# Last feed-forward stage: the hidden rounding moved to GpSimd, the residual split between ScalarE and GpSimd

**Profiler page.** How to read it: one execution, slowest core, us unless ns; L and a number is a source line. 1 busy time by engine, 2 the same in 40 slices (tenths; PEclk the granted TensorE clock), 3 DMA queues, 4 the chain that set the end, 5 groups by cost and what they waited for, 6 DMA issues and landing times.

```text
span 748.1 us, 24163 instructions
## 1 busy us (share of the span) xinstructions
PE 697.4 (93%) x9203; PEld 577.1 (77%) x9208; DVE 564.8 (75%) x1653; ACT 410.0 (55%) x888; POOL 390.4 (52%) x474
## 2 busy tenths in 40 slices
PE   3599999999999999999999999999999999997675
PEld 2378888888888888888888878788888888884444
DVE  4666876876786786787687675777887878787897
ACT  2335445454544544545444444566666766766896
POOL 2654664574584474465456462556565646631532
PEclk9789999999999999999999999999999999998999
DMA  9300000000000000000000000000000000000111
GB/s 269 101 10 11 2 11 10 2 8 8 8 0 8 8 0 8 8 0 8 8 0 0 1 7 9 6 11 6 12 5 4 8 4 8 0 2 1 29 41 44
DMA packets 23519, 12.96 MB, mean 17 GB/s; under 512 B 6400, under 2 KB 22608, under 8 KB 23472
## 3 DMA queue, kind: packets, MB, share of 16 engines
q1 hardware_dynamic: 22656, 11.96, 5.9%
q10 hardware_dynamic: 816, 0.36, 0.2%
HBM read 10.21 MB, written 2.10 MB: 16 GB/s over the span
## 4 chain that ended last, share of the span: by engine, by line
PE 83%; DVE 7%; POOL 3%; issue 3%; ACT 2%; ACTq 0%; DVEq 0%; POOLq 0%
PE bank L979 9%; PE bank L995 9%; PE bank L1015 8%; PE bank L1607 5%; PE bank L983 5%; PE bank L911 5%; PE bank L932 4%; PE bank L1640 4%; PE bank L1006 4%; PE bank L912 3%; PE bank L913 3%; PE bank L948 2%; PE bank L1625 2%; PE bank L1583 2%; PE bank L957 2%
## 5 line engine op out<-in xcount | busy, mean ns | idle before, releaser
L571 POOL TENSOR_TENSOR a_turned<-a_turned,a_rope 128x512 f32<-128x512 f32 x64 | 81.9, 1279 | 180.4 <-DVE a_turned L656 180.4
L830 ACT ACTIVATE a_probs<-bank 77x512 f32<-77x512 f32 x128 | 71.0, 592 | 66.1 <-PE bank L983 65.2
L808 ACT COPY a_vs<-bank 77x512 f32<-77x512 f32 x64 | 37.4, 584 | 102.9 <-PE bank L913 102.9
L653 DVE TENSOR_TENSOR a_straight<-bank,a_rope 128x512 f32<-128x512 f32 x64 | 44.0, 688 | 61.4 <-PE bank L913 57.7
L572 POOL TENSOR_TENSOR a_qr<-a_straight,a_turned 128x512 f32<-128x512 f32 x64 | 82.4, 1287 | 5.0
L979 PE MATMUL bank<-a_qr,a_kr 64*77 64x128 f32 x1024 | 71.4, 279 | 2.1 <-ACT a_probs L830 0.3
L979 PEld LDWEIGHTS bank<-a_qr,a_kr 64*77 64x77 f32 x1024 | 56.5, 145 | 16.7 <-ACT a_fold L825 8.8
L995 PE MATMUL bank<-a_vs,a_probs 77*64 77x65 f32 x2048 | 67.8, 224 | 0.0
L995 PEld LDWEIGHTS bank<-a_vs,a_probs 77*64 77x64 f32 x2048 | 63.3, 139 | 3.9
L1015 PE MATMUL bank<-a_wo,a_oTn 128*128 128x128 f32 x512 | 64.0, 278 | 0.0
L699 DVE TENSOR_REDUCE a_am<-bank 128x6 bf16<-128x462 f32 (+1 forms) x96 | 50.3, 581 | 16.7 <-PE bank L957 16.7
(11 more groups left out here) (263 smaller groups left out, 1873.8 us busy)
## 6 DMA issues: line engine op xcount, KB each, us to landing
out<-x_all SPq DMA_DIRECT2D x16, 128.0 KB, 1.8
x_all<-in_x_dram SPq DMA_DIRECT2D x7, 256.0 KB, 5.8
a_ctx_in<-in_ctx SPq DMA_DIRECT2D x16, 77.0 KB
a_mask_in<-in_mask SPq DMA_DIRECT2D x16, 77.0 KB
a_wv<-in_ctx SPq DMA_DIRECT2D x16, 77.0 KB
a_wq<-in_Wq SPq DMA_DIRECT2D x1, 512.0 KB, 5.1
a_wk<-in_Wk SPq DMA_DIRECT2D x1, 512.0 KB, 6.6
a_wv<-in_Wv SPq DMA_DIRECT2D x1, 512.0 KB, 7.4
```

The source lines that it names most:

```text
L571: steps.link(nc.gpsimd.tensor_tensor(tv, tv, rope[:, 1:2, :].broadcast_to([128, 4, S]), ALU.mult))
L653: steps.did(nc.vector.tensor_tensor(straight[k % 3][:].rearrange("p (n s) -> p n s", s=S), pv.rearrange("p (n s) -> p n s", s=S), rope[:, ...
L830: nc.scalar.activation(probs[:, 4 * g:4 * g + 4, :], ps[ST_BANK[g]][0:KL, :].rearrange("p (h s) -> p h s", s=S), ACT.Exp).then_inc(s_free[ ...
```

**Starting point.**

| what | value |
| --- | --- |
| median of 3 executions | 750.26 us (749.95 to 751.04) |
| the profiled execution | 751.36 us |
| its span in the trace | 748.1 us |
| granted TensorE clock, mean of the span | 0.983 |
| TensorE, VectorE, ScalarE, GpSimd busy | 93%, 75%, 55%, 52% of the span |

**Task.**

```python
def _act_quant(x):
    scale = 127.0 / jnp.clip(jnp.max(jnp.abs(x), axis=-1, keepdims=True), 1e-05)
    xq = jnp.clip(jnp.round(x * scale), -128.0, 127.0) / scale
    return x + jax.lax.stop_gradient(xq - x)
def _bitlinear(x, w):
    return jnp.einsum('bsi,oi->bso', _act_quant(x), _weight_quant(w))
...
gate = jax.nn.silu(_bitlinear(x, w_gate))
up = _bitlinear(x, w_up)
return _bitlinear(gate * up, w_down)
...
x = x + _L1_ffn_ref(_layernorm(x, axis=-1), L1_ffn_w_gate, L1_ffn_w_up, L1_ffn_w_down)
```

**Change tried.** For the 14 units 0 to 13 the residual leaves VectorE. ScalarE reads each half of the last product out of its bank, scaled by `d_step`, into a new buffer `y` (`product_in`, two buffers), and GpSimd adds both halves to x in one operation (`add_rows`). ScalarE in turn gives up its half of the rounding: GpSimd rounds both halves. Units 14 and 15 keep VectorE's residual. `y_free` is replaced: TensorE's last product of units 1 to 14 waits for `y_in` (the bank was read), SyncE's stores of units 0 to 13 wait for `x_done` (GpSimd's addition), and the last units use `x_last`. VectorE's hidden product of half 0, too, now waits for GpSimd's rounding of the unit whose buffer it takes over. In ScalarE's iteration the order is Silu of u + 1, the reads of u - 1, the product of u - 2; in GpSimd's it is both roundings of u, `d_step` of u, the addition of u - 2.

```diff
--- before.py
+++ after.py
@@ -1771,11 +1771,13 @@
     d_step = [sb(f"d_step{i}", [S, 2], F32) for i in range(3)]
 
     dve_step, pool_step = sem("dve_step"), sem("pool_step")
-    ht_ready, d_ready = [sem(f"ht_ready{e}") for e in range(2)], sem("d_ready")
-
-    gate_full, up_full, silu_ready, h_free, hid_scaled, h_turned, hqT_ready, y_full, y_free = (
+    ht_ready, d_ready, y_in, x_done = [sem(f"ht_ready{e}") for e in range(2)], sem("d_ready"), sem("y_in"), sem("x_done")
+    x_last = sem("x_last")
+    y = [sb(f"y{i}", [S, 2, D], F32) for i in range(2)]
+
+    gate_full, up_full, silu_ready, h_free, hid_scaled, h_turned, hqT_ready, y_full = (
         sem(n) for n in ("gate_full", "up_full", "silu_ready", "h_free", "hid_scaled", "h_turned",
-                         "hqT_ready", "y_full", "y_free"))
+                         "hqT_ready", "y_full"))
     pX, pU, pG, pH, pY = bank[0], (bank[1], bank[4]), bank[2:4], bank[5:7], bank[7]
 
     def product(u, e):
@@ -1783,14 +1785,16 @@
         return pX[:, 0:D] if (u, e) == (UNITS - 1, 1) else pY[:, D * e:D * e + D]
 
     def sync(sp):
-        def store(u):
-
-            sp.wait_ge(y_free, 2 * u + 2)
+        def store(u, added, n):
+
+            sp.wait_ge(added, n)
             sp.dma_start(t["out"][bass.ds(2 * u, 2)].rearrange("b s d -> s b d"),
                          x[:, bass.ds(2 * u, 2), :]).then_inc(t["x_out"], 16)
 
-        with sp.Fori(0, UNITS) as u:
-            store(u)
+        with sp.Fori(0, UNITS - 2) as u:
+            store(u, x_done, u + 1)
+        for u in (UNITS - 2, UNITS - 1):
+            store(u, x_last, u - UNITS + 3)
         sp.wait_ge(t["x_out"], 16 * UNITS)
         yield
 
@@ -1801,8 +1805,14 @@
 
             if u > 0:
                 pool.wait_ge(h_turned, 2 * u)
-            nc.gpsimd.tensor_scalar(ht[:, 1, :], hid[h][:, 1, :], h_scale[h][:, 1:2], MAGIC, ALU.mult,
-                                    ALU.add).then_inc(ht_ready[1], 1)
+            for e in range(2):
+                nc.gpsimd.tensor_scalar(ht[:, e, :], hid[h][:, e, :], h_scale[h][:, e:e + 1], MAGIC, ALU.mult,
+                                        ALU.add).then_inc(ht_ready[e], 1)
+
+        def add_rows(u):
+            pool.wait_ge(y_in, u + 1)
+            rows = x[:, 2 * u:2 * u + 2, :]
+            nc.gpsimd.tensor_tensor(rows, rows, y[u % 2][:], ALU.add).then_inc(x_done, 1)
 
         def down_steps(u):
             h = u % 2
@@ -1826,6 +1836,8 @@
         for u in range(UNITS):
             round_hidden(u)
             down_steps(u)
+            if u > 1:
+                add_rows(u - 2)
             if u == 0:
                 round_rows(LAST - 1)
             if u == 1:
@@ -1842,8 +1854,8 @@
             h = u % 2
             dve.wait_ge(silu_ready, 2 * u + e + 1)
             dve.wait_ge(up_full, 2 * u + e + 1)
-            if u > 1 and e == 1:
-                dve.wait_ge(ht_ready[1], u - 1)
+            if u > 1:
+                dve.wait_ge(ht_ready[e], u - 1)
             nc.vector.scalar_tensor_tensor(hid[h][:, e, :], pU[e][:], u_step[:, 2 * u + e:2 * u + e + 1],
                                            silu[:, e, :], ALU.mult, ALU.mult).then_inc(h_free, 1)
 
@@ -1861,8 +1873,9 @@
             for e in range(2):
                 if e == 0 or u == UNITS - 1:
                     dve.wait_ge(y_full, 2 * u + (1 if u == UNITS - 1 else 2) + e)
-                nc.vector.scalar_tensor_tensor(x[:, 2 * u + e, :], product(u, e), d_step[u % 3][:, e:e + 1],
-                                               x[:, 2 * u + e, :], ALU.mult, ALU.add).then_inc(y_free, 1)
+                last = nc.vector.scalar_tensor_tensor(x[:, 2 * u + e, :], product(u, e), d_step[u % 3][:, e:e + 1],
+                                               x[:, 2 * u + e, :], ALU.mult, ALU.add)
+            last.then_inc(x_last, 1)
 
         dve.wait_ge(front.steps_ready, 1)
         hidden(0, 0)
@@ -1870,8 +1883,6 @@
         hidden(0, 1)
         for u in range(UNITS):
             hidden_steps(u)
-            if u > 1:
-                residual(u - 2)
             if u == 0:
                 front.row_steps(steps, LAST - 1)
                 dve.wait_ge(t["second_free"][1], 2 * B)
@@ -1903,13 +1914,14 @@
                 nc.scalar.activation(silu[:, e, :], pG[e][:], ACT.Silu,
                                      scale=g_step[:, 2 * u + e:2 * u + e + 1]).then_inc(silu_ready, 1)
 
-        def round_hidden(u):
-            h = u % 2
-            act.wait_ge(hid_scaled, u + 1)
-            if u > 0:
-                act.wait_ge(h_turned, 2 * u - 1)
-            nc.scalar.activation(ht[:, 0, :], hid[h][:, 0, :], ACT.Identity, bias=plus_magic[:, 0, :],
-                                 scale=h_scale[h][:, 0:1]).then_inc(ht_ready[0], 1)
+        def product_in(u):
+            act.wait_ge(y_full, 2 * u + 2)
+            act.wait_ge(d_ready, u + 1)
+            if u > 1:
+                act.wait_ge(x_done, u - 1)
+            for e in range(2):
+                last = nc.scalar.activation(y[u % 2][:, e, :], product(u, e), ACT.Identity, scale=d_step[u % 3][:, e:e + 1])
+            last.then_inc(y_in, 1)
 
         def hidden_in(u):
             for e in range(2):
@@ -1926,13 +1938,12 @@
                 act.wait_ge(front.steps_ready, 2)
             if u + 1 < UNITS:
                 gate(u + 1)
-            else:
+            if u > 0:
                 hidden_in(u - 1)
-            round_hidden(u)
+            if u > 1:
+                product_in(u - 2)
             if u in (2, 6):
                 front.rows_in(act, LAST - 1 + u // 6, pX)
-            if 0 < u < UNITS - 1:
-                hidden_in(u - 1)
         hidden_in(UNITS - 1)
 
     def tensor(pe):
@@ -1963,8 +1974,10 @@
                 pe.wait_ge(hqT_ready, 2 * u + e + 1)
                 if u == 0:
                     pe.wait_ge(t["second_free"][1], 2 * B)
+                elif e == 0 and u < UNITS - 1:
+                    pe.wait_ge(y_in, u)
                 elif e == 0:
-                    pe.wait_ge(y_free, 2 * u)
+                    pe.wait_ge(x_last, 1)
                 for c in range(NC):
                     last = nc.tensor.matmul(product(u, e), hqT[:, e, c, :],
                                             wT[2][:, c, :], start=c == 0, stop=c == NC - 1)
```

**After the run.** The edit hardly moved the run time (-0.42%).

The changed kernel takes 747.68 us (median of 7, 746.15 to 748.41) against 750.78 in runs of the kernel before beside it: ratio 0.9958, 95% interval 0.9947 to 0.9970. A second set of 12 runs gave 748.13 us and 0.9967 (0.9955 to 0.9979). So it is 0.3 to 0.4% faster; 748.2 had been forecast.

The account below looks back on a forecast made before the run. VectorE was taken to bound the kernel, with ScalarE close behind. Start +0.75, ten units -3.5 and end +0.65 gave -2.1 us, so 749.3 for the profiled execution and 748.2 us as median; range 745.6 to 750.8.

Parts of the forecast that it names:

- VectorE's loop: VectorE's own work per unit in the last stage, without the residual: 3.50 - 0.52 = 2.98 us.
- ScalarE's pair of reads: ScalarE's two reads of the product bank per unit: 0.64 us together, its busy time 2.76 us a unit.
- second rival: Loop over the product bank is the bound, 3.21 us if the pair costs 0.89: 749.6 us, chance 0.15.
- The loop over the bank: Turn, read turned halves, read product, multiply into the freed bank, turn: 2.96 us, just below VectorE's loop.
- GpSimd's chain: GpSimd's two roundings, small step and addition end 2.64 us behind the turn and fit into 2.98.
- Held steps: VectorE's 128x2 step, begun inside GpSimd's addition, ends 0.29 us later in every second unit; mean unit 3.13 us.
- Unit 8: In this unit ScalarE also reads the front's rows: 0.35 us more in the ten units.
- Start: One more GpSimd rounding ahead of unit 3's normalised rows, steps held, residuals saved: +0.75 us (-0.35 to +1.1).
- End: Units 14 and 15: TensorE's product waits for ScalarE's read and the last turns come later, +0.65 us.
- Total: Whole kernel, start, ten units and end together: 0.75 - 3.5 + 0.65 = -2.1 us.
- The third rival: TensorE's clock falls at the start as it waits longer for GpSimd, costing 2.3 us: 750.5 us, chance 0.10.
- The fourth rival: GpSimd's addition comes late and holds every step, units above 3.5 us: 753.0 us, chance 0.12.

Follow-up runs that it names:

- x1: Changed kernel with GpSimd's addition placed ahead of its small step of the down product: ratio 0.9957 to the kernel before.
- x5: Changed kernel with TensorE's transposes of the last front rows moved behind the turn and ScalarE's read of them an iteration later: ratio 0.9945.
- x6: Changed kernel with the edits of x1 and x5 together: ratio 0.9943 to the kernel before.
- x2: Changed kernel with VectorE's 128x2 step written as two operations of one column each: ratio 0.9946 to the kernel before.
- x7: Changed kernel with the edits of x2 and x5 together: ratio 0.9942 to the kernel before.
- x10: Changed kernel with GpSimd adding the product rows a second time into a spare tile: 749.02 us, ratio 0.9979.
- x8: x7 with ScalarE rounding half 0 in units 0 and 1, as in the kernel before: 745.47 us, ratio 0.9927.
- x9: x8 with TensorE turning unit 14 ahead of the product of unit 13 and unit 15 ahead of that of unit 14: 745.66 us, ratio 0.9939.
- x12: Changed kernel with only ScalarE's read of the last front rows an iteration later, TensorE's transposes left in place: ratio 0.9959.
- x3: Kernel before with GpSimd rounding both halves and ScalarE none, the residual staying on VectorE: ratio 1.0003.

**Why the prediction came out.**

- **VectorE's loop**, 2.98: 3.01 where nothing holds it (x1, x5, x6). Right.
- **ScalarE's pair of reads**, 0.64: 0.62 to 0.63. Right; the 0.89 bound of the second rival was far off. Its busy time of a unit, 2.76, was too low: 2.94. The 2.84 it was worked out from is an average over 48 us with the idle end in it; the middle units before had 3.12. ScalarE has 0.07 us of slack under VectorE's 3.01, not 0.22.
- **The loop over the bank**, 2.96, "just below VectorE's": 3.01 in x5, where it is seen at work. The product starts 0.14 behind the read, not 0.06. In x2, where VectorE takes 3.05, the turn comes closer by 0.04 a unit (1.36 to 1.02 behind), which gives 3.01 again. So the two loops are equal, and the second rival's point (no slack) was nearer than its chance.
- **GpSimd's chain**, 2.64 behind a turn: the turn of 727.02 ends at 728.06, and the addition behind its roundings ends at 730.68, 2.62 later. Right.
- **Held steps**, 0.29 in every second unit, mean 3.13: 0.20 and 3.12. Right, and shown: without holds (x1) 3.01.
- **Unit 8**, 0.35: *the step that failed.* Units 7 and 8 took 1.61 more than two unheld ones of 3.01. Of this 0.87 is the wait for the Silu behind the front's read (the 0.81 shown, and the usual overlap of 0.06), 0.36 the stop of 0.30 that isn't the read's (x7), and 0.38 the longer holds (0.32 and 0.40 instead of 0.17). The later the turn, the more the read costs: 0.87 in both executions of the changed kernel and in x10, where the turns came out of the start 1.3 to 1.6 us behind and stood at 2.0 when the read came; 0.17 in x1 at 1.35; nothing in x6 at 0.92, where the read stands an iteration later. The sum priced engines by busy time and loops by length, and had no term for how far one loop lags another. The same lag made VectorE wait 0.24 and 0.61 for a Silu in unit 5. Ten units therefore gave 2.3 and 2.0 in two executions, not 3.5.
- **Start**, +0.75: -0.27 and +0.18. The rounding ahead of the normalised rows cost 0.65 in the second execution (6.58 against 5.93; x8 takes it back), as forecast at 0.69; in the first 0.22, where the turn of unit 0 took 1.51 instead of 1.91. The hold of unit 3 came (0.70), that of unit 4 didn't (0.17 at 700.88), and the one of before at this place, 0.33, went: 0.55 + 0.16 too much.
- **End**, +0.65: +0.60 and +0.61. Right; the turn of unit 14 came 0.76 behind the maxima and the last one 3.01 later, against 0.82 and 2.96.
- **Total**: -2.1 forecast; the stage -2.0 and -1.2, the medians -3.1 and -2.2. Two terms were off in opposite directions: 0.6 to 1.0 too dear at the start, 1.2 to 1.5 too much hoped of the ten units. That they nearly cancel is luck, and the forecast owes part of its closeness to it.
- **The third rival** wasn't idle: the clock did fall. The turn of unit 3 (701.25) took 1.47, and 1.91 in the second execution. VectorE didn't wait for it there, only behind it, in unit 5 (0.24 and 0.61). x8 and x9 have the same code in the start, x8 with a fall (0.50 from 698.3 to 700.3), x9 without: 20.25 and 20.33, so nothing like the 2.3 us of that rival. What the fall does go with is a late turn of unit 4: 0.77 behind in x8, 0.30 in x9, 1.91 in the changed kernel with its longer fall. The held step goes with it as well: in the five executions that came out of the start late (the turn of unit 3 starts 1.26 to 1.61 behind the maxima of unit 4: the changed kernel twice, x5, x10, x12) the step of unit 3 took 0.70 or 0.71 and the turn of unit 3 at least 1.47; in the six that didn't (0.03 to 0.91: x1, x2, x6 to x9) that step took at most 0.29 and the turn 1.04. x2 takes away the holds and little else, which speaks for the hold; but its clock fell earlier too (0.60 from 698 to 700, 1.00 from 702), and in x3, with no hold, the turn took 1.82. Whether the hold or the clock makes the loop late stays open.
- **The fourth rival** would take a later addition; x10 shows that even an occupied GpSimd paces units at 3.14, not at 3.5.

**What to carry to other kernels.**

When work leaves the leading engine, write down every loop through a single buffer in the same way as the engine's own: here a shorter VectorE loop could not have gone below 3.01 us, because the bank's loop was as long, and either half of the change alone bought nothing. Then ask how far the loops lag behind each other where the steady part begins: a lag costs nothing while both run at one pace, and is paid at the next extra job (0.87) or at the end (0.79). And price an engine's busy time in the steady units, not over a stretch that holds its idle end. Where GpSimd gets long work beside VectorE, see which small VectorE operations can fall into it; here those of one column passed freely.

**What the runs showed of the hardware.**

- A held operation lasted to the end of the one GpSimd instruction that it began in (0.64 us, ending 0.03 behind it, in x10), and was let through between two that followed each other without a gap.
- Small VectorE operations of two to eight columns were held (the step of 128x2, and in x1 a 128x4 copy, 0.56, and a 128x8 operation, 0.79), one-column ones and the reciprocal were not. GpSimd's own 128x2 step didn't hold one either: VectorE's step at 707.41 took 0.17 beside GpSimd's 707.37 to 707.66.
- VectorE stopped for 0.30 us ahead of one and the same instruction of its program in nine executions of eight kernels, with nothing that it was seen to wait for. The profile can put such a stop down to whatever ended last before it, here a Silu that was over for 0.22 us.
